# An attention block with matmuls in quarters of the array, and its x update split between two engines

**Profile.** The page is one execution under the profiler, slowest core; times in us unless marked ns, Lnnn a source line. Parts: engine busy times, 40 slices in busy tenths (PEclk is TensorE's granted clock), DMA queues, the critical chain, the costliest instruction groups (busy, mean ns, idle before and its releaser), DMA issues. The chain is left out here.

```text
span 1242.5 us, 20220 instructions
## 1 busy us (share of the span) xinstructions
PE 1147.9 (92%) x6594; PEld 625.4 (50%) x6594; DVE 1104.6 (89%) x1521; ACT 648.7 (52%) x1518; POOL 417.1 (34%) x384
## 2 busy tenths in 40 slices
PE   3169999999999999999998899999999999999995
PEld 2156766766766776776763333333333333333331
DVE  4648999999999999999995799999999999999995
ACT  1356787787777777777763224233323422342422
POOL 3112313312322322322321344444444453455440
PEclk9989999999999999999999899999999999999998
DMA  8010111111101101101000000030001100030003
GB/s 300 18 33 18 33 29 27 35 27 29 30 25 34 25 25 34 25 25 35 18 13 14 1 1 1 1 63 5 1 1 29 40 2 1 1 68 1 1 1 68
DMA packets 87508, 35.34 MB, mean 28 GB/s; under 512 B 70209, under 2 KB 86850, under 8 KB 86930
## 3 DMA queue, kind: packets, MB, share of 16 engines
q1 hardware_dynamic: 85634, 33.81, 10.3%
q0 software_dynamic: 768, 0.33, 0.1%
q10 hardware_dynamic: 1040, 0.35, 0.1%
HBM read 26.09 MB, written 8.39 MB: 28 GB/s over the span
## 5 line engine op out<-in xcount | busy, mean ns | idle before, releaser
L1012 PE MATMUL acc<-mixed,cwp 128*128 128x512 f32 x768 | 354.8, 607 | 4.0 <-DVE mixed L1073 2.5
L1012 PEld LDWEIGHTS acc<-mixed,cwp 128*128 128x128 f32 x768 | 139.7, 191 | 217.8 <-issue 214.5
L1030 ACT ACTIVATE y<-acc,cols 128x1024 f32<-128x1024 f32 x96 | 111.8, 1210 | 249.2 <-PE acc L1022 249.2
L769 POOL TENSOR_TENSOR rstd<-var,half 128x8 f32<-128x8 f32 x32 | 80.2, 2507 | 382.0 <-DVE var L733 382.0
L1022 PE MATMUL acc<-mixed,cwp 64*64 64x512 f32 x1536 | 184.2, 600 | 11.4 <-POOL mixed L1073 11.4
L485 DVE TENSOR_TENSOR prod<-qkv 128x1024 f32<-128x1024 f32 x128 | 155.7, 1218 | 3.9 <-DVE qkv L675 1.5
L495 DVE TENSOR_TENSOR prod<-attn,qkv 128x1024 f32<-128x1024 f32 x128 | 153.2, 1216 | 0.0
L521 PE MATMUL b<-consts,prod 128*128 128x128 f32 x1024 | 139.1, 281 | 1.2 <-DVE prod L485 1.0
L1072 POOL TENSOR_TENSOR mixed<-xs 128x256 f32<-128x256 f32 x92 | 83.0, 902 | 156.7 <-DVE xs L1061 156.7
L1038 DVE TENSOR_TENSOR y<-y,acc 128x512 f32<-128x512 f32 x192 | 120.5, 679 | 15.6 <-ACT y L1030 15.6
L540 PE MATMUL b<-consts,prod 128*128 128x128 f32 x1024 | 128.8, 273 | 0.8 <-DVE var L733 0.3
(11 more groups left out here) (165 smaller groups left out, 1612.7 us busy)
## 6 DMA issues: line engine op xcount, KB each, us to landing
xs<-in_x SPq DMA_DIRECT2D x4, 2048.0 KB, 16.5
xa<-in_x SPq DMA_DIRECT2D x32, 256.0 KB, 2.7
xr<-in_x SPq DMA_DIRECT2D x64, 128.0 KB, 2.8
out_y<-xs SPq DMA_DIRECT2D x32, 256.0 KB, 4.7
cw<-in_L_conv_w POOLq DMA_DIRECT2D x2, 144.0 KB, 4.1
consts<-in_consts ACTq DMA_DIRECT2D x1, 192.0 KB
group<-in_consts SPq DMA_DIRECT2D x1, 64.0 KB
w1n<-in_L_conv_w ACTq DMA_DIRECT2D x1, 64.0 KB
```

Of the source, the lines that this page charges most:

```text
L1012: pe.matmul(psum[PSUM_PAIR[v, q, j]][i][:, :, :], weights(v, i, j).rearrange("p n o -> p (n o)"), mixed[v][i][:, s0:s0 + WIDE, j, :], star ...
L1030: act.activation(pairs(y[i][q][:, :, :]), m1, ACT.Identity, bias=cols[:, (6, 8)[v]:(7, 9)[v]]).then_inc(m1_out[i][q], 1)
```

**Timings so far.**

| what | us |
|---|---|
| median of 3 runs | 1245.43 |
| the profiled execution | 1244.47 |
| its span | 1242.5 |
| TensorE matmul busy | 1147.9 |
| VectorE busy | 1104.6 |
| scalar engine busy | 648.7 |
| GpSimd busy | 417.1 |

**Task.**

```python
xn = group_norm(x)                                   # 8 groups
t = einsum('bchw,oc->bohw', xn, ciw) + cib           # then (b, pixels, c)
t = t + pe[:b][:, None, :]
q, k, v = ...(_ln(t) @ wq.T ...) @ win.T             # 8 heads of 8
attn = softmax(q k^T / sqrt(8))                      # 8 x 8 images, per pixel and head
z = (attn v) @ wout.T + bout
t = z + t
a = _ln(t) @ w1.T + b1
g = t @ w2.T + b2
t = (a * gelu(g)) @ w3.T + b3 + t
out = einsum('bchw,oc->bohw', t, cow) + cob + x
```

**Change tried.** Matmuls whose weights are the same 64 x 64 block twice on the diagonal (t, the out projection z1, centring), and those of cow, are each issued as matmuls of 64 x 64 weights, four of them on the four quarters of the array. This changes which images lie in which half and so the order of buffers (`tt`, `gel`, `gated`, the view of `xs`). The matmul with the mean matrix has two columns where it had 128. The x update of VectorE becomes a copy with bias on the scalar engine and an addition on GpSimd. The output part of a tile moves one iteration later, so the pipeline has five stages; all lists have a new order, and every iteration is unrolled.

```diff
         def pe_t(pe, t, k):
             wait_loaded(pe, xa_in, t, k)
-            wait(pe, tn2_done, t - 3)
-            for p in range(PAIRS):
-                m = pe.matmul(b2[:, TILE * p:TILE * (p + 1)], top["resT"][:, p, :], xa[k % 2][:, p, :], start=True, stop=True)
+            wait(pe, raw_out[1], t)
+            for j in range(2):
+                for e in range(2):
+                    for d in range(2):
+                        m = pe.matmul(q_ps[half(d), e, 0, TILE * j:TILE * (j + 1)], top["resT"][half(e), 2 * d + j, half(e)],
+                                      xa[k % 2][half(e), 2 * d + j, :], start=True, stop=True)
...
         def pe_z1(pe, t):
             wait(pe, z_out, t + 1)
+            wait(pe, shift_done, upto(t + 2))
             wait(pe, gelu_out[0], t)
-            pe.matmul(b6[:, :], top["woutT"][:, :], z[:, :], start=True, stop=True).then_inc(z1_mm, 1)
+            for e in range(2):
+                for d in range(2):
+                    m = pe.matmul(zb[half(d), e, 0:HALF], top["woutT"][half(e), half(e)],
+                                  z[half(e), HALF * d:HALF * (d + 1)], start=True, stop=True)
...
-            pe.matmul(b4[:, :], center, z1[k % 2][:, :], start=True, stop=True).then_inc(cen2_mm, 1)
+            for d in range(2):
+                for e in range(2):
+                    m = pe.matmul(cb[half(e), d, 0:HALF], center[half(d), half(d)],
+                                  z1[k % 2][half(d), HALF * e:HALF * (e + 1)], start=True, stop=True)
...
-                m = pe.matmul(b4[:, P * p:P * (p + 1)], sq2[:, TILE * p:TILE * (p + 1)], cmean, start=True, stop=True)
+                m = pe.matmul(b4[:, 2 * p:2 * p + 2], sq2[:, TILE * p:TILE * (p + 1)], cmean[:, ::C], start=True, stop=True)
...
+        def pe_cow(pe, t, k):
+            for d in range(2):
+                for r in range(2):
+                    m = pe.matmul(out_of(d, r), top["cowT"][half(d), :], rows(z1[k % 2][half(d), :], r), start=False, stop=True)
+            m.then_inc(cow_mm, 1)
...
+        def act_x(act, t, d):
+            wait(act, cow_mm, t + 1)
+            act.activation(x_view(t, d), x_psum(d), ACT.Identity, bias=cols[:, 4:5]).then_inc(x_out[d], 1)
+
+        def pool_x(pool, t, k, d):
...
-            dve.scalar_tensor_tensor(
-                xs[:, e::2, bass.ds(t, 1), 1:1 + HW].rearrange("p q s w -> p q (s w)"),
-                (b5, b7)[e][:, 0:PAIRS * HW].rearrange("p (q w) -> p q w", q=PAIRS), cols[:, 4:5],
-                xr[k % 2][:, e::2, :], ALU.add, ALU.add).then_inc(x_done[e], 1)
+            wait(pool, x_out[d], t + 1)
+            pool.tensor_tensor(x_view(t, d), x_view(t, d), xr_view(k, d), ALU.add).then_inc(x_done[d], 1)
...
         def run(eng, iteration):
-            def peeled(t):
-                iteration(eng, t, t % RING, [0 <= t - s < TILES for s in range(4)])
-            for t in range(8):
-                peeled(t)
-            with eng.Fori(8 // RING, 28 // RING) as ring:
-                for k in range(RING):
-                    iteration(eng, ring * RING + k, k, [True] * 4)
-            for t in range(28, TILES + 4 - 1):
-                peeled(t)
+            for t in range(TILES + 5 - 1):
+                iteration(eng, t, t % RING, [0 <= t - s < TILES for s in range(5)])
```

More of the change, by code:

```diff
@@ L337, in _ @@
             for m in range(2):
-                pe.matmul(pt[1][C * m:C * m + C, 3 * C:3 * C + PAIRS], pen[:, :], ident[0:B, m:B:2], start=True, stop=True)
+                pe.matmul(pt[1][C * m:C * m + C, 3 * C:3 * C + PAIRS], pen[:, :],
+                          ident[0:B, 4 * m:4 * m + 4].rearrange("b (j e) -> b e j", e=2), start=True, stop=True)
             pe.transpose(pt[1][:, C:2 * C], cow2[:, :, :].rearrange("p a b -> p (a b)"),
@@ L383, in _ @@
                 half = slice(C * m, C * m + C)
-                mm = pe.matmul(pt[0][half, 0:PAIRS], ciwT[half, :], gb[half, :], start=True, stop=True)
+                for k in range(2):
+                    mm = pe.matmul(pt[m][C * k:C * k + C, 0:2], ciwT[half, :], gb[half, 2 * k:2 * k + 2], start=True, stop=True)
             mm.then_inc(pe_done, 1)
@@ L429, in attention_block, with half @@
         rrep = sb("rrep", [P, B, C])
-        gel = [sb(f"gel{e}", [P, N]) for e in range(2)]
-        gated = [sb(f"gated{e}", [P, N]) for e in range(2)]
+        gel = sb("gel", [P, 2 * N])
+        gated = sb("gated", [P, 2 * N])
         q_ps = ctx.enter_context(nc.psum_tensor("q_ps", [P, 2, 2, 4 * C], F32))
-        b2 = ps("b2", [P, 512])
-        b3 = ps("b3", [P, 512])
-        b4 = ps("b4", [P, 512])
+        cb = ctx.enter_context(nc.psum_tensor("cb", [P, 2, 512], F32))
+        zb = ctx.enter_context(nc.psum_tensor("zb", [P, 2, 512], F32))
         b5 = ps("b5", [P, 512])
-        b6 = ps("b6", [P, 512])
         b7 = ps("b7", [P, 512])
+        b4, b2 = cb[:, 0, :], cb[:, 1, :]
+        b6, b3 = zb[:, 0, :], zb[:, 1, :]
+        HALF = N // 2
+        def half(k):
+            return slice(C * k, C * k + C)
         xa_in, xr_in = [sem("xa_in0"), sem("xa_in1")], [sem("xr_in0"), sem("xr_in1")]
@@ L444, in attention_block @@
         t_mm, t_out = sem("t_mm"), sem("t_out")
-        qkv_mm, scoresT_mm, scores_mm, av_mm = sem("qkv_mm"), sem("scoresT_mm"), sem("scores_mm"), sem("av_mm")
+        scoresT_mm, scores_mm, av_mm = sem("scoresT_mm"), sem("scores_mm"), sem("av_mm")
         z1_mm, cen2_mm, g_mm, var2_mm = sem("z1_mm"), sem("cen2_mm"), sem("g_mm"), sem("var2_mm")
-        rstd2_mm, a_mm = sem("rstd2_mm"), sem("a_mm")
+        rstd2_mm, a_mm, cow_mm = sem("rstd2_mm"), sem("a_mm"), sem("cow_mm")
         out_mm = [sem(f"out_mm{e}") for e in range(2)]
-        squares_out, raw_out, scaled_out, scoresT_out = sem("squares_out"), sem("raw_out"), sem("scaled_out"), sem("scoresT_out")
+        scaled_out, scoresT_out = sem("scaled_out"), sem("scoresT_out")
         z_out, z1_out, sq2_out, cen2_out, exp_out = sem("z_out"), sem("z1_out"), sem("sq2_out"), sem("cen2_out"), sem("exp_out")
+        qkv_mm, squares_out, raw_out = [[sem(f"{n}{g}") for g in range(2)] for n in ("qkv_mm", "squares_out", "raw_out")]
+        x_out = [sem(f"x_out{d}") for d in range(2)]
         gelu_out = [sem(f"gelu_out{e}") for e in range(2)]
@@ L506, in pe_qkv @@
             wait(pe, t_out, t + 1)
-            wait(pe, raw_out, 2 * t + g)
+            if g == 0:
+                wait(pe, t_out, t + 1)
+            else:
+                wait(pe, raw_out[0], t + 1)
             for p in range(2):
[L509 to L513, removed]
+                for d in range(2):
+                    m = pe.matmul(q_ps[:, d, p, :], tt[k][half(d), TILE * (2 * g + p):TILE * (2 * g + p + 1)],
+                                  top["basis"][half(d), :], start=True, stop=True)
+            m.then_inc(qkv_mm[g], 1)
         def pe_scores_t(pe, t, b):
             if b == 0:
-                wait(pe, t_out, upto(t + 2))
+                wait(pe, sq2_out, t - 1)
+                wait(pe, cen2_out, t - 1)
             wait(pe, p1_dve, DUOS * t + b + 1)
@@ L545, in pe_z1 @@
             wait(pe, z_out, t + 1)
+            wait(pe, shift_done, upto(t + 2))
             wait(pe, gelu_out[0], t)
-            pe.matmul(b6[:, :], top["woutT"][:, :], z[:, :], start=True, stop=True).then_inc(z1_mm, 1)
+            for e in range(2):
+                for d in range(2):
+                    m = pe.matmul(zb[half(d), e, 0:HALF], top["woutT"][half(e), half(e)],
+                                  z[half(e), HALF * d:HALF * (d + 1)], start=True, stop=True)
+            m.then_inc(z1_mm, 1)
         def pe_center(pe, t, k):
             wait(pe, z1_out, t + 1)
+            wait(pe, tn2_done, t)
             wait(pe, z_out, t + 1)
-            pe.matmul(b4[:, :], center, z1[k % 2][:, :], start=True, stop=True).then_inc(cen2_mm, 1)
+            for d in range(2):
+                for e in range(2):
+                    m = pe.matmul(cb[half(e), d, 0:HALF], center[half(d), half(d)],
+                                  z1[k % 2][half(d), HALF * e:HALF * (e + 1)], start=True, stop=True)
+            m.then_inc(cen2_mm, 1)
         def pe_g(pe, t, k):
             wait(pe, z1_out, t + 1)
-            wait(pe, shift_done, upto(t + 2))
             wait(pe, z1_out, t + 1)
-            for e in range(2):
-                half = slice(C * e, C * e + C)
-                pe.matmul((b6, b3)[e][:, :], top["w2T"][half, :], z1[k % 2][half, :], start=True, stop=True).then_inc(g_mm, 1)
+            wait(pe, z1_out, t + 1)
+            for d in range(2):
+                pe.matmul((b6, b3)[d], top["w2T"][half(d), :], z1[k % 2][half(d), :], start=True, stop=True).then_inc(g_mm, 1)
         def pe_var2(pe, t):
@@ L579, in pe_a, with pe_out @@
             wait(pe, tn2_done, t + 1)
-            wait(pe, x_done[0], t)
-            wait(pe, x_done[1], t)
+            wait(pe, x_out[0], t)
+            wait(pe, x_out[1], t)
             for e in range(2):
-                half = slice(C * e, C * e + C)
```

(232 more changed lines are left out.)

22 lines of the change are left out of this document (3 added, 19 removed).

**Estimate beforehand.** TensorE was taken to bound the attention stage; at 17.0 us per tile, 1.4 less, some 32 tiles save 45 us, the longer pipeline gives back about 4, convolution unchanged: 1204 us, range 1182 to 1235.

**After the run.** The edit saved 4.1% of the run time.

The changed kernel took 1193.25 us, the median of 4 runs (1192.36 to 1194.28), beside 1244.68 us before: a ratio of 0.9586, with a 95% interval of 0.9569 to 0.9603. It is 51 us faster.

The account below looks back on a forecast made before the run.

Parts of the forecast that it names:

- TensorE bounds the attention stage; it will need 1.8 us less per tile, 1.5 of it from the quarters: Attention stage, TensorE: savings of 0.2 for t, 0.4 each for z1 and centring, 0.5 cow, 0.3 variance.
- Two columns for 128 in the variance matmul save 0.3 us: Attention stage, TensorE: the mean-matrix matmul with two columns for 128 saves 0.3 us per tile, an estimate.
- VectorE loses the x updates and comes to 16.2 us per tile: Attention stage, VectorE: without both x updates, 0.9 us per tile, its work falls from 17.1 to 16.2.
- Three engines near their limit, none fully busy, so the tile takes 17.0 us: Attention stage: TensorE 16.6, VectorE 16.2, scalar engine 15.2, in one chain of waits; tile 17.0 us, 1.4 less.
- TensorE's sum of 16.6: Attention stage: TensorE's forecast need per tile, about 18.4 - 1.8 = 16.6 us.
- The allowance of 0.4 us on top: Attention stage: tile taken as 17.0 us where TensorE needs 16.6, as a chain of waits leaves no engine fully busy.
- Tiles bring 45 us, the fifth stage costs 4 at the ends: Attention stage: 1.4 us less per tile over some 32 tiles, 45 us; one more pipeline stage gives back about 4.
- The other side, a scalar engine that waits over 3.5 us per tile,: Scalar engine's in-order queue waits for TensorE results: tile 18.8 us, kernel about 1258; slower given 0.10.

**Why the prediction was mostly right, and where it missed.**

The main cause: the gain comes from TensorE, which bound the attention stage and does 2.1 us less per tile, 1.95 of it because t, the out projection, centring and cow run as 64 x 64 matmuls on the four quarters of the array side by side. With the full matmuls put back into the changed kernel (images then end in other places, in buffers of the same shapes), cow in two pieces and the mean matrix with 128 columns as before, and everything else of the change left in, it took 1241.41 us, against 1193.25 with the quarters and 1244.7 before.

- *TensorE bounds the attention stage; it will need 1.8 us less per tile, 1.5 of it from the quarters.* Right, with the size low. The out projection z1 saved 0.46 us (0.4 forecast), centring 0.36 (0.4), cow 0.68 (0.5), t 0.45 (0.2): 1.95 for 1.5. W3, whose halves now follow each other, saved 0.16 (not forecast). That quarters run side by side was read from the convolution stage of the trace before, and that carried over to matmuls with a half or a quarter as many columns. By the Trainium skill, TensorE: Matmul & The Clock Gate, Part 3, matmuls on different tiles of the array run concurrently; the trace agrees, with 0.55 us for t in quarters against 1.00 for the same products over the full array. For t the forecast counted only the columns that stream. Its weight loads were busy for 15.5 us in 16 tiles before, 0.97 per tile, and for 9.4 us in 18 tiles after, 0.52: each time about as long as the step. So the smaller weights may be what t gained by; no run separates the two.
- *Two columns for 128 in the variance matmul save 0.3 us.* Wrong. Its 8 records took 0.89 us, and 0.90 before. In the new order with 128 columns they took 0.98, so at most 0.1 us is gained. Each needs a new load of 128 x 128 weights, and the weight loads were busy for 17.5 us in 18 tiles of the 300 us stretch, 0.97 per tile, about as long as the step itself. By the Trainium skill, TensorE: Matmul & The Clock Gate, section "LDWEIGHTS (loading the stationary operand)", a load takes its columns divided by 1.2 in ns, which would be an estimate of 8 x 107 = 853 ns. The trace comes near it, with 111 ns per record from start to start; the load's own record shows 192 ns, as neighbouring loads overlap.
- *VectorE loses the x updates and comes to 16.2 us per tile.* This is the step that failed: the sum put nothing for what GpSimd's two additions do to VectorE. VectorE's four value products grew from 4.54 to 5.44 or 5.62 us where the additions run, 0.98 us per tile on the mean, which is about what the x updates had cost. With the x update put back on VectorE the kernel took 1191.96 us, the same as with the split. With the additions left out (the result then lacks the residual) the products were back at 4.55 us and the kernel took 1175.35 us. The split buys nothing because GpSimd takes back what it relieves VectorE of. By the Trainium skill, SBUF — State Buffer, section "Who interferes with whom", a VectorE instruction with two inputs in SBUF contends with a GpSimd instruction that reads SBUF, and the one that came second waits for the other's whole instruction. The trace agrees that they contend: both instructions read two buffers in SBUF, and of the four products the first two took 1.22 us and the last two, with two additions beside them, 1.66 or, in every other tile, 1.75. Whether such a lock is the reason was not tested by a run, and what a product lost to an addition, 0.44 to 0.53 us, was less than the 0.64 us of an addition that ran while VectorE was idle.
- *Three engines near their limit, none fully busy, so the tile takes 17.0 us.* It took 16.60, and VectorE was busy for all of the 300 us. That the time came near was in part luck, as three errors partly cancel. TensorE's sum of 16.6 was 0.56 too high: it started from one iteration of 18.43 us where the mean is 18.23, and took off 1.8 where 2.1 was saved; with the additions left out and TensorE busy throughout, a tile took 16.04. The allowance of 0.4 us on top was about right against that 16.04, but what filled it was VectorE's slowed products and not waits in the chain. The scalar engine was busy for 265.74 us of the 300, 14.7 per tile for 15.2 forecast, and did not bind.
- *Tiles bring 45 us, the fifth stage costs 4 at the ends.* The tiles brought 50.5 us. The ends cost nothing: together they were 1.5 us shorter. With the full matmuls in the five stages, VectorE's first z1 instruction started at 104.5 us, not 103.1 as before, and the convolution began 32.9 us after the last one, not 30.7. So the longer pipeline, with the new order and the unrolling, did cost 3.6 us at the ends, and the quarters took it back there too. Sum forecast -41, sum measured -52; the difference of 11 us is half in the tiles and half in the ends, which left the time within the range but below its centre.
- *The other side, a scalar engine that waits over 3.5 us per tile,* did not occur. In the 300 us it waited 19.2 us for the value sums, 8.6 for q, 6.6 for the scores: 34.4 in 18 tiles, 1.9 each. By its own numbers that case would have been 15.2 + 3.5 = 18.7 us per tile and about 1254 us, not 18.8 and 1258.

**What to carry to other kernels.**

Where TensorE bounds a stage and its weights are block diagonal, the halves of zeros are worth taking out: four quarter matmuls took 0.55 to 0.62 of the full one's time. Cutting the columns of a matmul whose weights change each time brought next to nothing (0.89 us for 0.90) where the weight load already took as long. Before moving work from VectorE to GpSimd, look at what VectorE runs at that time: here the move cost as much as it relieved. The kernel without the additions, 17.9 us faster, bounds what a placement of the additions beside instructions that they do not slow could bring; no such placement was tried.

**What the runs showed of the hardware.**

GpSimd's additions of two SBUF buffers of 128x256 each slowed a VectorE product of two SBUF buffers of 128x1024 from 1.22 to 1.66 us, one product for each addition, 0.44 us each; in every other tile they took 1.75 us, 0.53 more. The additions were slowed too: the last two of the stage, which ran while VectorE was idle, took 1.23 us together, and the two beside the products 2.89.

```profile
632.38 1.23 POOL L813 TENSOR_TENSOR xs<-xs,xr 128x256 f32<-128x256 f32 x2 [7.95 <-ACT xs L804]
```

GpSimd's power on 128x8 elements, which ran from 410.11 to 412.66 us and reads two SBUF buffers as well, did not slow the products beside it: they took 1.22 us, as others. It was itself longer, 2.55 us against 1.65 for the one at 621.41 us, beside which VectorE was idle. The extra 0.90 us is near the 0.97 us from its start to the next product's start at 411.08 us, so it looks as if the power had waited for the product that was under way and then held up nothing that can be seen. No run tested this reading.

Quarters kept their gain down to 128 columns: 16 records took 0.55 us, 34 ns each.
